# Attention loop of a decoder block: r's product with its decay on GpSimd, and new orders of work for all engines

## The diff under test

The step `rw` moves from VectorE's list to GpSimd's, with the same waits and the same signal, and all five orders are replaced. In the new orders `ld_x` is a step of the current batch early in SyncE's list, with `xbias` and `deq0` as "+" steps at the end of GpSimd's; one semaphore increment stands ahead of the load of x. The `turn` steps stand at new places.

```diff
--- before.py
+++ after.py
@@ -697,28 +697,28 @@
 
 
 SP_ORDER = order("""
-    ld_rkv0+ ld_rm3 ld_rkv1+ ld_c ld_t0+ ld_rm0+ ld_rm1+ ld_g2 ld_g3 ld_rkv2+ st_t0 ld_rkv3+ ld_t1+ ld_rm2+ ld_g0+ ld_g1+
-    st_x st_t1 ld_x+
+    ld_rm3 ld_rkv0+ ld_x ld_rkv1+ ld_c ld_rm0+ ld_g2 ld_t0+ ld_g3 ld_rm1+ ld_rkv2+ st_t0 ld_g0+ ld_g1+ ld_rkv3+ ld_rm2+
+    ld_t1+ st_x st_t1
 """)
 POOL_ORDER = order("""
-    xbias deq0 tobase0+ grid1 deq1 tobase1+ scat grid0+ left
+    rw0+ tobase0+ rw1+ grid1 deq1 rw2+ tobase1+ scat left rw3+ xbias+ grid0+ deq0+
 """)
 ACT_ORDER = order("""
-    vbd0+ pos1_3 sqr1_2 ysq2 grstd1 kbd0+ kbd1+ pos1_4 grstd2 vn0+ sqr1_3 ysq3 turn0 pos1_5 grstd3 turn1 vbd1+ sqr1_4 turn2
-    mag0+ pos0_0+ uT0+ kbd2+ sqr1_5 turn3 turn4 turn5 turn6 pos0_1+ pos0_2+ sqr0_0+ sqr0_1+ vn1+ pos0_3+ vbd2+ uT1+ pos0_4+
-    sqr0_2+ sqr0_3+ pos0_5+ kbd3+ ysq0+ vbd3+ rstd turn7 turn8 turn9 turn10 turn11 turn12 turn13 turn14 turn15 mag1+ vn2+
-    sqr0_4+ sqr0_5+ pos1_0+ grstd0+ pos1_1+ uT2+ ysq1+ vn3+ sqr1_0+ sqr1_1+ uT3+ pos1_2+
+    uT1 pos0_5 sqr0_3 vn2 mag1 vbd3 uT2 kbd0+ grstd0 sqr0_4 vbd0+ pos1_0 sqr0_5 pos1_1 ysq1 vn3 uT3 grstd1 sqr1_0 pos1_2
+    sqr1_1 ysq2 kbd1+ vbd1+ pos1_3 sqr1_2 ysq3 turn0 grstd2 turn1 pos1_4 turn2 grstd3 turn3 mag0+ sqr1_3 turn4 sqr1_4 pos1_5
+    vn0+ kbd2+ sqr1_5 pos0_0+ pos0_1+ uT0+ sqr0_0+ vn1+ pos0_2+ sqr0_1+ kbd3+ pos0_3+ vbd2+ pos0_4+ rstd turn5 turn6 turn7
+    turn8 turn9 turn10 turn11 turn12 turn13 turn14 turn15 sqr0_2+ ysq0+
 """)
 DVE_ORDER = order("""
-    rw0+ zn1 err1_3 gated1 round0 zn2 base0+ sums1_3 kn0+ err1_4 gated2 attm0_0+ zn3 attm0_1+ gated3 turn0 sums1_4 turn1
-    err1_5 turn2 rw1+ err0_0+ kn1+ sums1_5 turn3 scan0+ pick1 err0_1+ attm1_0+ sums0_0+ sums0_1+ res0 turn4 res1 err0_2+
-    res2 attm1_1+ kn2+ round1 err0_3+ base1+ sums0_2+ res3 sums0_3+ moments turn5 err0_4+ err0_5+ scan1+ attm2_0+ h turn6
-    turn7 turn8 turn9 turn10 turn11 turn12 turn13 turn14 turn15 rw2+ kn3+ sums0_4+ attm2_1+ zn0+ err1_0+ sums0_5+ gated0+
-    scan2+ rw3+ err1_1+ pick0+ scan3+ sums1_0+ err1_2+ sums1_1+ attm3_0+ attm3_1+ sums1_2+
+    err1_0 attm3_1 scan3 err1_1 sums1_0 zn1 err1_2 round0 gated1 base0+ sums1_1 kn0+ sums1_2 attm0_0+ zn2 err1_3 attm0_1+
+    gated2 zn3 gated3 turn0 err1_4 turn1 attm1_0+ sums1_3 turn2 sums1_4 turn3 err1_5 turn4 res0 sums1_5 err0_0+ err0_1+
+    scan0+ pick1 sums0_0+ res1 res2 round1 kn1+ sums0_1+ res3 err0_2+ err0_3+ moments kn2+ base1+ sums0_2+ attm1_1+ h turn5
+    turn6 turn7 turn8 turn9 turn10 turn11 turn12 turn13 turn14 turn15 attm2_0+ scan1+ attm2_1+ err0_4+ sums0_3+ scan2+
+    err0_5+ zn0+ gated0+ sums0_4+ kn3+ sums0_5+ attm3_0+ pick0+
 """)
 PE_ORDER = order("""
-    sc3 var2 vT0+ y3 turn0 kT0+ var3 turn1 turn2 turn3 turn4 sc0+ u0+ kT1+ vT1+ sc1+ wo0 wo1 wo2 u1+ kT2+ wo3 turn5 turn6
-    turn7 turn8 turn9 turn10 turn11 turn12 turn13 turn14 turn15 y0+ vT2+ sc2+ kT3+ var0+ u2+ y1+ vT3+ var1+ u3+ y2+
+    sc3 vT3 var1 u3 y2 kT0+ y3 turn0 var2 sc0+ var3 turn1 turn2 turn3 turn4 vT0+ sc1+ wo0 u0+ vT1+ wo1 wo2 kT1+ wo3 turn5
+    turn6 turn7 turn8 turn9 turn10 turn11 turn12 turn13 turn14 turn15 kT2+ u1+ y0+ vT2+ sc2+ u2+ var0+ kT3+ y1+
 """)
 
 EARLIER = 64
@@ -837,6 +837,7 @@
                 elif kind == "ld_x":
                     done(sp, h_ready, 4 * b)
                     done(sp, x1_stored, 16 * b)
+                    sp.sem_inc(passed, 1)
                     sp.dma_start(xb[:], x_v[ds(b, 1)].rearrange("o p t c -> p (o t) c")).then_inc(x_loaded, 16)
                 elif kind == "st_x":
                     done(sp, x1_ready, 4 * b + 4)
@@ -857,8 +858,15 @@
             g_ = nc.gpsimd
 
             def step(body, b, kind, i):
-                n = N0 + 2 * b + (i[0] if i else 0)
-                if kind == "tobase":
+                g = i[0] if i else 0
+                U, p = 4 * b + g, g % 2
+                n = N0 + 2 * b + g
+                if kind == "rw":
+                    pool.wait_ge(loaded[p], 48 * (2 * b + g // 2 + 1))
+                    done(pool, y_filled, U - 1)
+                    g_.tensor_tensor(rw[p][:].rearrange("p (c t) -> p c t", t=Q), rkv[p][:, 0, :].rearrange("p (c t) -> p c t", t=Q),
+                                     bc(k.wb[:, g:g + 1, :], NCH, Q), ALU.mult).then_inc(rw_ready, 1)
+                elif kind == "tobase":
                     q.to_base(pool, n, i[0])
                 elif kind == "grid":
                     q.to_grid(pool, n, i[0])
@@ -882,6 +890,7 @@
                     pool.sem_inc(rows_left, 1)
 
             pool.sem_inc(rows_left, EARLIER)
+            pool.sem_inc(rw_ready, EARLIER)
             program(pool, POOL_ORDER, step)
 
         @block.scalar
@@ -957,7 +966,7 @@
             v = nc.vector
             for x in rm:
                 v.memset(x[:], 0.0).then_inc(blank, 1)
-            for x in (rw_ready, kn_ready, attm_ready, scanned, zn_ready, gated, x1_ready, h_ready):
+            for x in (kn_ready, attm_ready, scanned, zn_ready, gated, x1_ready, h_ready):
                 dve.sem_inc(x, EARLIER)
 
             def step(body, b, kind, i):
@@ -980,11 +989,6 @@
                     q.select(dve, n, g)
                 elif kind == "round":
                     q.round_clip(dve, n)
-                elif kind == "rw":
-                    dve.wait_ge(loaded[p], 48 * (2 * b + g // 2 + 1))
-                    done(dve, y_filled, U - 1)
-                    v.tensor_tensor(rw[p][:].rearrange("p (c t) -> p c t", t=Q), rkv[p][:, 0, :].rearrange("p (c t) -> p c t", t=Q),
-                                    bc(k.wb[:, g:g + 1, :], NCH, Q), ALU.mult).then_inc(rw_ready, 1)
                 elif kind == "kn":
                     done(dve, u_filled, U - 1)
                     for x in range(2):
```

## What the kernel has to compute

```python
wb = (w[:, None] ** t)[None, :, :, None]
def step(state, chunk):
    rr, kk, vv = chunk
    att = rr @ kk * Wm
    y = att @ vv + rr @ state * wb
    state = ws * state + kk * wkv @ vv
    return (state, y)
...
x = x + attention(layernorm(x))
x = x + experts(layernorm(x), context)
x = x + ffn(layernorm(x), dequantized w_fc, w_proj)
```

## Baseline

| what | before |
| --- | --- |
| median of 3 runs | 1181.43 us |
| profiled execution, its own time | 1177.35 us |
| its span in the trace | 1175.6 us |
| PE busy | 1040.7 us, 89% |
| DVE (VectorE) busy | 759.4 us, 65% |
| ACT (ScalarE) busy | 571.6 us, 49% |
| POOL (GpSimd) busy | 176.5 us, 15% |
| granted TensorE clock, mean | 0.938 |

### One profiled run, no edit

One profiled execution on the slowest core, in us unless ns is written; L12 is line 12 of the kernel. 1 busy time (PEld: TensorE's weight loads), 2 busy tenths in 40 slices (PEclk: granted clock), 3 DMA queues, 4 the chain that ended last, 5 costly groups with the idle time before them and its releaser, 6 DMA issues. The chain is left out here.

```text
span 1175.6 us, 20959 instructions
## 1 busy us (share of the span) xinstructions
PE 1040.7 (89%) x7320; PEld 761.4 (65%) x7320; DVE 759.4 (65%) x1248; ACT 571.6 (49%) x938; POOL 176.5 (15%) x160
## 2 busy tenths in 40 slices
PE   3989898997388889869785999968999999999998
PEld 3444444443366555555445788858899898898997
DVE  4998989996499999989984433345253362452531
ACT  3756676666489666766633333333131241231320
POOL 1022121222104331422421000000000000000000
PEclk9989898999689979889796999988999999999999
DMA  8024243423445363632407333120110011011000
GB/s 296 29 75 166 104 149 139 152 108 134 149 138 172 109 228 112 215 109 101 152 35 251 135 108 123 66 81 19 37 37 36 18 53 36 18 36 54 1 19 18
DMA packets 55505, 118.16 MB, mean 101 GB/s; under 512 B 5848, under 2 KB 5904, under 8 KB 54928
## 3 DMA queue, kind: packets, MB, share of 16 engines
q1 hardware_dynamic: 52512, 108.82, 26.7%
q0 software_dynamic: 2560, 8.39, 2.2%
q10 hardware_dynamic: 368, 0.05, 0.0%
HBM read 69.27 MB, written 47.97 MB: 100 GB/s over the span
## 5 line engine op out<-in xcount | busy, mean ns | idle before, releaser
L230 ACT ACTIVATE q_d<-q_d,q_off 128x1024 f32<-128x1024 f32 x96 | 109.1, 1146 | 101.7 <-DVE q_d L178 101.6
L1615 PE MATMUL work<-ff_hT_hi,fc_hi 128*128 128x256 f32 x512 | 145.7, 285 | 1.9 <-DVE pj_lo L1543 1.9
L1617 PE MATMUL work<-ff_hT_hi,fc_lo 128*128 128x256 f32 x512 | 145.5, 284 | 0.0
L1616 PE MATMUL work<-ff_hT_lo,fc_hi 128*128 128x256 f32 x512 | 145.4, 284 | 0.0
L178 DVE SCALAR_TENSOR_TENSOR q_d<-q_t,q_a 128x1024 f32<-128x1024 int8 x96 | 134.1, 1404 | 11.5 <-ACT q_t L225 9.0
L1500 ACT ACTIVATE ff_relu<-work 128x256 f32<-128x256 f32 x128 | 48.1, 376 | 184.4 <-PE work L1617 184.4
L189 DVE TENSOR_REDUCE q_err<-q_d 128x16 f32<-128x1024 f32 x96 | 115.0, 1202 | 1.0 <-ACT q_d L230 0.6
L664 PE MATMUL work<-xm,wt 128*128 128x512 f32 x256 | 114.1, 604 | 1.2 <-ACT wt L457 1.2
L664 PE MATMUL scores<-xm,wt 128*128 128x512 f32 x256 | 111.2, 592 | 0.0
L225 ACT ACTIVATE q_t<-q_a,q_top 128x1024 int8<-128x1024 f32 x96 | 108.3, 1141 | 1.9 <-DVE q_d L178 1.1
L1564 DVE TENSOR_TENSOR ff_rT_lo<-ff_r,ff_rT_hi 128x256 fp32r<-128x256 f32 x128 | 54.4, 425 | 77.3 <-ACT ff_rT_hi L1481 77.3
(11 more groups left out here) (228 smaller groups left out, 1945.2 us busy)
## 6 DMA issues: line engine op xcount, KB each, us to landing
rkvg<-proj_out SPq DMA_DIRECT2D x64, 256.0 KB, 2.1
u_rkv<-rkvg SPq DMA_DIRECT2D x48, 256.0 KB, 3.7
h_sorted<-zeros SPq DMA_DIRECT2D x4, 1280.0 KB, 5.5
ex_h<-h_sorted SPq DMA_DIRECT2D x19, 256.0 KB, 2.9
y_sorted<-ex_y SPq DMA_DIRECT2D x19, 256.0 KB, 2.0
x_in<-in_x SPq DMA_DIRECT2D x4, 1024.0 KB, 5.4
q_w<-in_w_fc SPq DMA_DIRECT2D x8, 512.0 KB, 3.3
fc_deq<-q_y SPq DMA_DIRECT2D x8, 512.0 KB, 4.3
```

Of the source, the lines that this page charges most:

```text
L230: self.nc.scalar.activation(self.d[s % 2][:], self.d[s % 2][:], ACT.Square, bias=self.off[:, s:s + 1]).then_inc(self.sq_ready, 1)
L1615: t_.matmul(w, fc_hi[:, c, o], hh[:, c, :], start=(c == 0), stop=False)
L1616: t_.matmul(w, fc_hi[:, c, o], hl[:, c, :], start=False, stop=False)
L1617: m = t_.matmul(w, fc_lo[:, c, o], hh[:, c, :], start=False, stop=(c == 3))
```

## Timing with the edit

About level: a run takes 0.43% less time than it did.

The changed kernel takes 1177.53 us (median of 20 runs, 1173.75 to 1182.15), the kernel before 1182.34 us (median of 20 runs, 1176.18 to 1187.5). The ratio is 0.9957, with a 95% interval of 0.9942 to 0.9973: about 5 us faster. The profiled execution after took 1175.13 us, its span is 1173.4 us, 2.2 us under that of before. The traces show less of the gain than the medians do, as the profiled execution before (1177.35 us) lies 5 us under its median.

What follows compares the result with a forecast made beforehand. VectorE was taken to bound the loop over four batches, with TensorE close behind. 1181.4 us less 10.9 for the products, plus 3 for holding and 1 for TensorE, gave 1174.5; predicted 1174 us, 1164 to 1186 in 8 cases of 10.

Steps and rivals of the forecast that it cites:

- within 1%: Whole kernel: changed time within 1% of the time before, chance 0.63; faster by over 1% had 0.27, slower 0.10.
- The cause of the gain: Loop over four batches: 16 products of 0.682 us leave VectorE, taken to bound that stretch, for GpSimd's idle time.
- the first term: Loop over four batches: 16 products removed from VectorE, four per batch, 10.9 us subtracted from the kernel's time.
- GpSimd's time for the product, 1.0 us: GpSimd in the loop: 512 columns estimated at about 1.0 us, from 1.90 us for 1024; 4 us per batch fit.
- VectorE operations held by GpSimd's, 3 us taken off: Loop: a third of 16 more GpSimd operations meet VectorE operations and hold them, costing 3 us of the gain.
- swallows perhaps 1 us more: TensorE in the loop, at 87% to 91% of a window, takes perhaps 1 us of the gain.
- The orders, set at zero: Loop: new orders give the bias addition another partner, winning or losing up to 3 us a batch; counted as zero.
- the way to a slower kernel: Loop: late GpSimd holds loads, TensorE's y and differences; 3 us lost per batch, 1187 us; slower by over 1%: 0.10.
- Nothing changes before 300 and after 640 us: Outside the loop over four batches: nothing is changed before 300 us or after 640 us.

## Afterwards

### Why the prediction was right or wrong

The forecast was 1174 us, 1164 to 1186, with "within 1%" as the likeliest case; the kernel went from 1182.3 to 1177.5 us, a ratio of 0.9957 (0.9942 to 0.9973). Forecast were 7 us of gain, measured about 5. The number is right; three of the terms behind it are not, and their errors nearly cancel: the luck in it is told below.

**The cause of the gain: right.** The product of r with its decay off VectorE is what makes the kernel faster. Moved alone, in the orders of before, it gave 1177.0 us (0.9962, 0.9944 to 0.9979), the same as the whole change; so the new orders of five engines add nothing to the time that can be measured while GpSimd does the product.

**The size of the first term: wrong.** The sum took all 16 products, 10.9 us, as time of the loop, with VectorE as its limit (97% busy in three of four windows of 65 us, 90% in the third). With the product all but left out and nothing put on GpSimd the kernel took 1176.8 us (0.9966, 0.9946 to 0.9985): 10.2 us less VectorE work were worth 4 us, 2 to 6 by the interval. The rest became waiting: in that run's trace VectorE waited 11.1 us for TensorE's scores, where it had waited 5.5 us, and 5.7 us for uT (TensorE's chunk states, copied by ScalarE), where it had waited 2.3 us; the traced execution was 2.9 us slower than the run's median, so these sizes are upper ones. A busy share of 97% said that VectorE seldom waits, not that taking work from it leaves it as the limit. Two places give nothing back. Ahead of the first batch VectorE waits for its first loads anyway: before, 4.7 us for r, k and v and 3.9 us for the weight tile, in the changed kernel 11.7 us for the tile. And the epilogue, the steps of the last batch behind the loop, holds no product at all. In the traces of the two kernels whose TensorE code has no jumps (the kernel before and the product moved alone) the inner batches shrank by 3.1 us each at the mean and the ends by nothing.

**GpSimd's time for the product, 1.0 us: too low.** It took 1.27 us. The forecast halved the 1.90 us of an operation of twice the columns, and the time does not halve with the columns. Nothing hung on it: GpSimd had room.

**VectorE operations held by GpSimd's, 3 us taken off: right as a mechanism, wrong as a term.** That some VectorE operations end only with the GpSimd operation beside them is what the traces show; what it costs does not follow from the number of GpSimd operations, as the forecast had it. In the changed kernel the rows show less holding than before, in spite of 16 more operations: the scaled difference took 1280 ns at the mean against 1419 (48 times, 7.0 us less), the scan 680 against 836 (16 times, 2.5 us less), but two small operations of the selection took 788 against 258 (8 times, 4.2 us more) and 404 against 258 (1.1 us more). With the product moved alone there was more: the gating 1014 ns against 741 (4.3 us), the scan 948 against 836 (1.8 us), and VectorE's busy time fell by only 4.9 us instead of 10.9. Yet that kernel took 1177.0 us, and the one with the product left out and nothing held in its place 1176.8 us: in the old orders the holding cost no time that can be measured, probably because it fell into time in which VectorE would have waited. What is held hangs on which operation stands beside which. The Trainium skill, page "SBUF — State Buffer", section "SBUF: two separate sides", says that VectorE and GpSimd share a port pair under an exclusive lock, which a VectorE operation needs in a performance mode that uses two ports, or with two SBUF inputs against a GpSimd operation that reads SBUF, and that the loser waits for the whole instruction. The traces agree for two inputs: the scaled difference and the scan before, and the small operation of the selection after, were held to 4.19, 1.81 and 4.50 us, and a reduction with one input kept its 1.19 us beside a bias addition. One input does not always spare an operation: before, a multiplication of 16 columns by a scalar (0.17 us at its shortest) took 0.63 us at 400.19 us and ended with the GpSimd operation that had started at 397.97 us and took 2.82 us.

**TensorE, busy 87% to 91% of a window, "swallows perhaps 1 us more": wrong.** The share misreads the rows: in the third window TensorE was busy 50.4 of 65 us, 78%. And it did not get busier (1040.4 against 1040.7 us); VectorE's wait for its scores grew, from 5.5 us to 10.1 us, and to 12.4 us with the product moved alone. With the product moved alone, 7.9 of the 12.4 us are one wait behind a place that the forecast did not have, where TensorE stands still. In the changed kernel it idles 3.68 and 4.16 us at the head of the loop body, with no data outstanding that the profile names, and the score products after that take 6.69 and 6.41 us instead of 3.7, at granted clocks of 0.50 and 0.51. But the kernel before has the same in its third batch, 6.71 us idle and 5.26 us for the products. With TensorE's loop written out as straight code and all else kept, the kernel before took 1172.7 us (0.9926, 0.9898 to 0.9955), the one with the move alone 1169.5 us (0.9908, 0.9893 to 0.9922) and the changed kernel 1172.6 us (0.9935, 0.9918 to 0.9952; by itself it had 0.9957, 0.9942 to 0.9973). VectorE's wait for the scores fell to 0.6, 0.2 and 7.1 us. By the ratios straight code is worth 9, 6 and 3 us, the last with intervals that overlap. So the stall is a loss of its own, and it does not explain why the move gave 5 us and not 10.9: with straight code on both sides the move was worth some 2 us by the ratios, with intervals that overlap.

**The orders, set at zero: right in the sum, for no shown reason.** The forecast left them at zero because one move of the bias addition could win or lose 3 us a batch. In the traces the changed kernel won 7.2 us between the first and the third `h` (the normalized rows that end a batch's attention), 145.2 against 152.4 us, and took 62.2 against 56.2 us from the third to the fourth. In that last stretch VectorE was busy 53.6 us against 49.7 us: the new orders leave more of the last batch's work behind its loop.

**Luck in the number.** The first term was some 7 us too large. The 4 us taken off for holding and TensorE made up for over half of that, without being what the time went to. And the sum for the way to a slower kernel, a late GpSimd that loses 3 us in each of four batches with no gain left, is not what it says: that would be 1193 us; the 1187 us given is 12 us on top of the forecast, with its gain kept.

**Nothing changes before 300 and after 640 us: right.** The experts' first product stands 2.5 us earlier (635.77 against 638.31 us), the end of the span 2.2 us.

Open: what the new orders are worth. With the product cut to one column they gave 1173.4 us (0.9931, 0.9905 to 0.9958) against 1176.8 us (0.9966, 0.9946 to 0.9985) for the old ones, and seven of the eight executions of the new ones are faster than all twelve of the old ones. So without the product they are worth some 3 us, which GpSimd's product probably takes away again, by holding VectorE or by coming late; which of the two was not tried. With TensorE's loop as straight code it is the other way round: the product moved alone took 1169.5 us and the changed kernel 1172.6 us. A run of the new orders with the product on VectorE, at 1214.4 us, probably had the product in a bad place and answers nothing.

### What to carry to other kernels

A term taken off the busiest engine counts only for those of its operations that stand where that engine is the last to arrive; count them by batch, and leave out prologue and epilogue, before multiplying. Here 8 of 16 products, 5.5 us, stand between the first and the third batch's end, against some 4 to 5 us measured. When two engines are both busy 78% to 97%, ask what the second one does with an earlier start: here it waited in a place of its own. An unnamed idle stretch at the head of a loop body is worth one run with that engine's loop as straight code: it gave the kernel before some 9 us, twice what this change gave.

### What the runs showed of the hardware

A stall at the jump back. TensorE's idle stretches of 3.7 to 8.2 us stood at the head of its loop body and vanished with the jump. Not every jump costs that: the first of the two jumps cost 0.3 us in the kernel before and with the product moved alone. In the kernel before, the queue of instructions moved a packet of 16 KB in each of the microseconds 501 and 502, in the middle of the stall (500.0 to 506.7 us), while the data queues were full (501 to 502 us):

```profile
q1 hardware_dynamic: 161, 0.34, 104.7%
q8 instruction: 1, 0.02, 10.5%
```

With the product moved, TensorE reached the jump 1.6 us earlier and went on at 506.53 us, as good as the 506.69 us before. The Trainium skill, page "Runtime: NRT & Kernel Launch", section "Instruction fetch mechanics", says that prefetch is purely sequential and that a taken branch out of the window has to fetch its target by DMA first. With that rule the straight-code runs agree, and the two packets in the stall do; that the stall is this fetch is argued and not shown, as the packets do not say for which engine they were. It does not follow that bursts of data set the length: in the changed kernel the stall of 4.16 us fell into 4 us in which the DMA engines were busy 0.21 of the time. The queue of instructions moved a packet in each of the microseconds 490 and 491 there and none in the next three, and TensorE went on at 495.41 us. What sets the length was not tried.

Slow products behind a stall. After 8.17 us of idling, with the product moved alone, the granted clock was 0.54 over the next 6 us (from 506 us) and the score products took 6.20 us; in the same kernel as straight code they took 3.72 us at 1.00:

```profile
506.00:512.00 6.00, 5.47 (x14) 4.40 (x15) 1.48 (x3) 0.00 (x0) 0.00 (x0) 0.54 0.02 8
```

```profile
499.00:503.00 4.00, 3.85 (x24) 3.00 (x22) 3.90 (x4) 1.79 (x3) 3.68 (x2) 1.00 0.97 302
```

The stall is not the only way to such products. In the kernel before they took 5.26 us after 6.71 us of idling. In the changed kernel as straight code those of the third batch took 6.18 us at a granted clock of 0.58, with no idle time ahead of them and TensorE busy 4.42 of the 5 us before. So the slow products cannot be put down to the stall's idle time alone.
